# Queries laid out image by image, and denominators of a linear attention read by ScalarE

### Which function is being tuned?

```python
q, k, v = jnp.split(qkv, 3, axis=2)          # qkv and its aggregated copy: 2 x 128 channels each
q = jax.nn.relu(q); k = jax.nn.relu(k)
v = concatenate([v, ones], axis=2)           # one more row: it sums the keys
vk = jnp.einsum('bhds,bhes->bhde', v, k)
out = jnp.einsum('bhde,bhes->bhds', vk, q)
out = out[:, :, :-1] / (out[:, :, -1:] + 1e-15)
y = conv1x1(out, w_proj)                     # heads of 16 channels in layer 0, of 8 in layer 1
```

### Which lines change?

The two halves of qT are now written image by image: the copies out of PSUM read with a stride of 8 and write runs of 64 tokens per image. The output matmuls then read 128 neighbouring floats as their stationary tile. ScalarE reads the denominators (two activations per image, which add the small constant as a bias) between its copies; VectorE waits for them and inverts.

```diff
@@ -276,6 +276,7 @@
         w2proj = sb("w2proj", [P, P])
         b2proj = sb("b2proj", [P, P])
         eps5 = sb("eps5", [P, 1])
+        eps15 = sb("eps15", [P, 1])
         unused = sb("unused", [P, 1])
         insT = sb("insT", [P, 16])
         rmod = sb("rmod", [P, E8])
@@ -347,6 +348,7 @@
         half_added = sem("half_added")
         values_added = sem("values_added")
         bias_laid = sem("bias_rows_laid")
+        sums_taken = sem("denominators_taken")
         proj_ready = sem("proj_ready")
         ins_ready = sem("ins_ready")
         x_step = sem("x_step")
@@ -366,6 +368,14 @@
             first = half * P * B + b
             return buf[:, first:first + (P - 1) * B + 1:B]
 
+
+        def query_rows(i, s):
+
+            return qT[:, i].rearrange("p (b n) -> p b n", b=B)[:, :, s * (SEG // B):(s + 1) * (SEG // B)]
+
+        def by_image(p):
+
+            return p[:].rearrange("p (n b) -> p b n", b=B)
 
         def load_x(eng, piece):
             b = slice(2 * piece, 2 * piece + 2)
@@ -445,6 +455,7 @@
         def _(pool):
             pool.dma_start(pw[0][:], a["pw0"]).then_inc(dma["pw0"], 16)
             pool.memset(eps5[:], 1e-5).then_inc(eps_set, 1)
+            pool.memset(eps15[:], EPS_LIN).then_inc(eps_set, 1)
             pool.memset(G[:, :, 0:2 * B], 0.0).then_inc(pads_zeroed, 1)
             pool.memset(G[:, :, (HP - 2) * B:], 0.0).then_inc(pads_zeroed, 1)
             for s in range(2):
@@ -651,9 +662,10 @@
                     for h in range(HALF):
                         key = ("O", layer, HALF * b + h)
                         p = bank_for(key)
+                        t = HALF * b + h
                         for s in range(2):
                             n = P + heads
-                            ins = pe.matmul(p[:, s * n:(s + 1) * n], tile_tokens(qT[:, s], HALF * b + h),
+                            ins = pe.matmul(p[:, s * n:(s + 1) * n], qT[:, s, t * P:(t + 1) * P],
                                             M[layer][:, b, s], start=True, stop=True)
                         fills(ins, key)
                     if b >= 2:
@@ -1023,7 +1035,7 @@
                 for s in range(NS):
                     key = ("q", layer, s)
                     wait(act, filled(key))
-                    empties(copy(qT[:, 0, s * SEG:(s + 1) * SEG], ps(key)[:], relu=True), key)
+                    empties(copy(query_rows(0, s), by_image(ps(key)), relu=True), key)
                 act.wait_ge(pads_zeroed, 2)
                 for q in range(0, NQ, 2):
                     key = ("G", layer, q)
@@ -1037,20 +1049,33 @@
                     for s in range(0, NS, 2):
                         key = ("C", layer, c, s)
                         wait(act, filled(key))
-                        dst = qT[:, 1] if c == 0 else cm[:, c - 1]
-                        empties(copy(dst[:, s * SEG:(s + 1) * SEG], ps(key)[:], relu=c < 2), key)
+                        if c == 0:
+                            empties(copy(query_rows(1, s), by_image(ps(key)), relu=True), key)
+                        else:
+                            empties(copy(cm[:, c - 1, s * SEG:(s + 1) * SEG], ps(key)[:], relu=c < 2), key)
                 for b in range(B):
                     key = ("KVt", layer, b)
                     wait(act, filled(key))
                     v = ps(key)[:].rearrange("p (i h c) -> p i h c", i=2, h=HALF)
                     copy(ktm[:, 1, HALF * b:HALF * b + HALF], v[:, 0])
                     empties(copy(vtm[:, 1, HALF * b:HALF * b + HALF, 0:P], v[:, 1]), key)
-                for b in range(B):
-                    key = ("OT", layer, b)
-                    wait(act, filled(key))
-                    empties(copy(oT[:, :, b * SP:(b + 1) * SP], ps(key)[:].rearrange("p (s n) -> p s n", s=2)), key)
-
-            act.wait_ge(eps_set, 1)
+                heads = NH[layer]
+                for b in range(B + 2):
+                    if b < B:
+                        for h in range(HALF):
+                            key = ("O", layer, HALF * b + h)
+                            wait(act, filled(key))
+                            if b >= 2:
+                                wait(act, emptied(("O", layer, HALF * (b - 2) + h)))
+                            sums = ps(key)[:, 0:2 * (P + heads)].rearrange("p (s n) -> p s n", s=2)[:, :, P:P + heads]
+                            act.activation(den[:, b % 2, h, :, 0:heads], sums, ACT.Identity,
+                                           bias=eps15[:]).then_inc(sums_taken, 1)
+                    if b >= 2:
+                        key = ("OT", layer, b - 2)
+                        wait(act, filled(key))
+                        empties(copy(oT[:, :, (b - 2) * SP:(b - 1) * SP], ps(key)[:].rearrange("p (s n) -> p s n", s=2)), key)
+
+            act.wait_ge(eps_set, 2)
 
             def std(stage, s):
                 act.wait_ge(ln_var, stage * NS + s + 1)
@@ -1356,12 +1383,6 @@
                 def out_of(b, h):
                     return ps(("O", layer, HALF * b + h))[:, 0:2 * n].rearrange("p (s n) -> p s n", s=2)
 
-                def denominators(b):
-                    for h in range(HALF):
-                        wait(dve, filled(("O", layer, HALF * b + h)))
-                        ins = dve.tensor_scalar(den[:, b % 2, h, :, 0:heads], out_of(b, h)[:, :, P:n], EPS_LIN, None, ALU.add)
-                    return mark(ins)
-
                 def divided(b, inverted):
                     dve.wait_ge(dve_step, inverted)
                     if b >= 3:
@@ -1374,10 +1395,9 @@
                             ("O", layer, HALF * b + h))
 
                 for b in range(B):
-                    summed = denominators(b)
                     if b >= 1:
                         divided(b - 1, inverted)
-                    dve.wait_ge(dve_step, summed)
+                    dve.wait_ge(sums_taken, HALF * (layer * B + b + 1))
                     inverted = mark(dve.reciprocal(rden[:, b % 2, :, :, 0:heads], den[:, b % 2, :, :, 0:heads]))
                 divided(B - 1, inverted)
```

### What did one profiled run look like?

How to read it: one execution, slowest core, us unless ns; L and a number is a source line. 1 busy time by engine, 2 the same in 40 slices (tenths; PEclk the granted TensorE clock), 3 DMA queues, 4 the chain that set the end, 5 groups by cost and what they waited for, 6 DMA issues and landing times.

```text
span 587.5 us, 9212 instructions
## 1 busy us (share of the span) xinstructions
PE 549.6 (94%) x3538; PEld 489.2 (83%) x3538; DVE 342.0 (58%) x875; ACT 220.7 (38%) x453; POOL 158.7 (27%) x121
## 2 busy tenths in 40 slices
PE   4999999999999999979978877999979999999996
PEld 2799999985999999946867656899967788888896
DVE  6937743556457724675575896035667555555553
ACT  1750005024510023246575576731566123322212
POOL 2407757200058707206412553320100000000000
PEclk9999999999999999999995987999999999999999
DMA  9100021000000023020000000000000000000002
GB/s 308 33 15 2 1 85 52 1 1 0 2 1 1 1 77 120 19 73 2 0 1 1 1 1 2 0 1 1 1 2 0 2 1 1 1 1 1 1 1 73
DMA packets 9050, 12.99 MB, mean 22 GB/s; under 512 B 2688, under 2 KB 6912, under 8 KB 8752
## 3 DMA queue, kind: packets, MB, share of 16 engines
q1 hardware_dynamic: 7248, 11.48, 6.0%
q10 hardware_dynamic: 1696, 0.72, 0.4%
q0 software_dynamic: 64, 0.20, 0.1%
HBM read 11.35 MB, written 1.05 MB: 21 GB/s over the span
## 4 chain that ended last, share of the span: by engine, by line
PE 86%; DVE 7%; ACT 5%; issue 1%; DMA 1%; ACTq 0%; DVEq 0%
PE bank L594 18%; PE bank L946 10%; PE bank L685 7%; PE bank L687 7%; PE bank L686 7%; PE bank L656 5%; PE bank L557 4%; PE bank L563 3%; PE bank L886 3%; PE bank L631 2%; PE bank L920 2%; PE bank L541 2%; PE bank L607 2%; DVE X_tm L1596 2%; PE bank L582 2%
## 5 line engine op out<-in xcount | busy, mean ns | idle before, releaser
L422 POOL TENSOR_TENSOR ring<-band,pw 128x640 f32<-128x640 f32 x54 | 85.0, 1600 | 117.7 <-PE bank L594 100.4
L594 PE MATMUL bank<-ring,G 128*128 128x128 f32 x960 | 107.5, 275 | 0.0
L594 PEld LDWEIGHTS bank<-ring,G 128*128 128x128 f32 x960 | 107.4, 192 | 0.0
L1234 ACT ACTIVATE sil<-bank,b 128x512 f32<-128x512 f32 x64 | 43.7, 688 | 84.5 <-PE bank L687 84.4
L1713 DVE SCALAR_TENSOR_TENSOR act<-bank,b,sil 128x512 f32<-128x512 f32 x64 | 47.5, 750 | 33.9 <-ACT sil L1234 33.9
L422 DVE TENSOR_TENSOR ring<-band,pw 128x640 f32<-128x640 f32 x42 | 58.5, 1427 | 12.5 <-PE bank L594 12.5
L946 PEld LDWEIGHTS bank<-W,act 128*128 128x128 f32 x512 | 60.8, 192 | 2.6 <-issue 0.5
L946 PE MATMUL bank<-W,act 128*128 128x128 f32 x512 | 61.0, 275 | 0.0
L685 PE MATMUL bank<-xl,W1h 128*128 128x512 f32 x128 | 53.1, 415 | 0.0
L1723 DVE SCALAR_TENSOR_TENSOR X_tm<-bank,routing,X_tm 128x128 f32<-128x128 f32 x128 | 36.0, 345 | 28.0 <-PE bank L946 28.0
L686 PE MATMUL bank<-xh,W1l 128*128 128x512 f32 x128 | 50.6, 395 | 0.0
(11 more groups left out here) (229 smaller groups left out, 972.7 us busy)
## 6 DMA issues: line engine op xcount, KB each, us to landing
W1r<-in_W SPq DMA_DIRECT2D x8, 256.0 KB, 2.8
band<-in_band SPq DMA_DIRECT2D x4, 480.0 KB, 7.9
band<-in_band SPq DMA_DIRECT2D x1, 1920.0 KB, 7.8
W<-in_W SPq DMA_DIRECT2D x1, 1024.0 KB, 4.9
out<-fin SPq DMA_DIRECT2D x4, 256.0 KB, 2.2
x_in<-in_x ACTq DMA_DIRECT2D x2, 256.0 KB, 4.1
x_in<-in_x SPq DMA_DIRECT2D x2, 256.0 KB, 3.7
betw<-in_betw SPq DMA_DIRECT2D x1, 512.0 KB, 3.6
```

The lines of the kernel that those rows point to most:

```text
L422: return eng.tensor_tensor(ring[:, (layer * NG + g) % RING].rearrange("p k (c w) -> p k c w", c=GC), band[:, g].unsqueeze(2).to_broadcast( ...
L594: ins = pe.matmul(p[:, i * P:(i + 1) * P], G[:, g, kh * B:kh * B + P], ring[:, (layer * NG + g) % RING, kh], start=(kh == 0), stop=(kh == ...
L1234: empties(act.activation(sil[:, n % 2, f], ps(key)[:], ACT.Silu, bias=b1[:, e, f:f + 1]), key)
```

### How fast was the old version?

| | |
|---|---|
| time, median of 3 | 589.29 us (589.21 to 594.03) |
| span of the profiled execution | 587.5 us |
| TensorE busy | 549.6 us (94%) |
| VectorE busy | 342.0 us (58%) |
| ScalarE busy | 220.7 us (38%) |
| chain that ended last, TensorE's share | 86% |
| of it the output matmuls, L656 | 5% |
| output stage of layer 0, output stage of layer 1, first us on the chain | 109.12, 231.95 |
| ScalarE copy oT<-bank, 128x512, one | 0.60 us |
| VectorE den<-bank, 128x32 in layer 1, one | 0.19 us |
| mean granted TensorE clock | 0.974 of full speed |

### Did it help?

Run time went down by 2.9%.

The changed kernel takes 572.91 us (median of 4, 572.83 to 573.02), against 589.25 us before in the same comparison (median of 4). The ratio is 0.9714, 95% interval 0.9675 to 0.9752; the two medians alone give 0.9723. The spans of the two profiled executions are 587.5 and 571.1 us, 16.4 us apart.

A forecast was written before the change was run, and what follows sets the result against it. The prediction took TensorE's strided weight loads to bound both output stages of the linear attention. Passes were to give 7.7 + 7.4 = 15.1 us, with 0.5 us a layer allowed for lag: 574 us, range 571 to 579 us.

The forecast's parts named there:

- The main cause: Linear attention output stage, both layers: TensorE bound by weight loads, 334 ns at stride eight, 190 contiguous; 0.239 us a pass.
- The pace after: Output stages: passes fall from 0.239 to 0.118 and 0.125 us, taking away 7.7 and 7.4 us, together 15.1 us.
- The end of the stage: End of each output stage: 0.5 us a layer allowed for lag; the present 1 us stall should shrink.
- VectorE's room: Output stage, layer 1: VectorE takes 1.76 us an image with its denominators, becoming the limit; about 1.38 us without them.
- Its two reads an image: Output stage: ScalarE's two small reads take an estimated 0.2 us each; with a 0.60 us copy, near 1.0 us.
- The reordering copies: Copies reordering queries out of PSUM: strided reads may add some tenths of a us each, in stages with slack.
- contiguous against strided: Output matmuls: a contiguous stationary tile, instead of a stride of eight, returns passes to the pace of their columns.

### Why was the prediction right?

**The main cause.** In the output stage of the linear attention TensorE waited for its own weight loads. The queries were its stationary operand, read with a stride of eight floats; such a load took 334 ns and let one matmul pass through every 0.239 us. It was not the clock, which was granted in full over the stage (1.00), and not the number of columns: the kv product (tokens times the weights of keys and values), strided in the same way, also has a pass every 0.239 us, with 256 columns in place of 136. With the queries laid out image by image the load takes 190 ns and a pass 0.116 us in layer 0 and 0.122 us in layer 1. With the layout alone, and the denominators still on VectorE, the two stages fell from 19.13 and 19.18 us to 11.54 and 11.95 us, which is 14.8 of the 16.64 us that both parts bring. With the move to ScalarE alone and the strided layout, the kernel took 588.07 us, a ratio of 0.9968 to the kernel before, and the two stages gave 1.56 us.

**The pace after.** The prediction scaled the 0.112 us of passes with 129 columns by the number of columns, to 0.118 and 0.125 us, and so took 15.1 us off the passes. They gave 15.4 us. The step from the duration of a load to the pace of the stage held, because all 64 passes of each layer were on the chain and nothing else there took over.

**The end of the stage.** The prediction named the stall of a microsecond before the transposes of the last but one image and expected it to shrink, but it also set 0.5 us a layer aside for lag, and so gave nothing for it in the sum. This term was mis-sized: the stall vanished. VectorE used to divide each image behind the denominators of the next; now it divides at once. The transposes and the stall together gave 0.75 us in layer 0 and 0.49 us in layer 1. These 1.24 us are about what separates the predicted 574 us from 572.91 us.

**VectorE's room.** One step was wrong, and it did no harm only because the change takes the denominators off VectorE anyway. The prediction had VectorE as the limit in layer 1 if it kept the denominators, since the durations for one image add up to 1.76 us against TensorE's 1.42 us. The run with the layout alone shows VectorE at 1.42 us an image, TensorE's own pace: records of neighbouring instructions on VectorE overlap, and 0.54 + 0.38 + 0.75 us passed in 1.42 us. What the move to ScalarE brings is the order at the end of the stage, not throughput.

**ScalarE.** Its two reads an image were put at an estimated 0.2 us each, after VectorE's; they take 0.27 us in layer 0 and 0.29 us in layer 1. With its copy of 0.60 us that is under 1.2 us an image, below TensorE's 1.37 and 1.42 us, so the missed size changed nothing.

**The reordering copies.** The prediction allowed them some tenths of a microsecond each, in stages with room. They cost nothing: 597 ns on ScalarE and 692 ns on VectorE, before and after. A run that skipped the reordering and kept the contiguous tiles had output stages of 10.51 and 11.18 us, against 10.50 and 11.17 us with it.

**Where the slow load begins.** The prediction said contiguous against strided. That was wider than the cause. With the output matmuls reading other tiles of the same queries, the load took 196 ns at a stride of two floats and 328 ns at four, beside 190 ns contiguous and 334 ns at eight. The Trainium skill, in "SBUF — State Buffer", section "Door 1: The DMA port swizzle (why `[64,N]` ≈ `[32,N]`)", says that SBUF is read in lines of 16 bytes and that full bandwidth needs at least two hits in a line. By that rule two fp32 values a line at a stride of two are fast and one a line at a stride of four is slow, and the trace agrees at both points. The same note goes on to put the stride that is free at 4 fp32 values; here a stride of four cost 328 ns against 190 ns, and the measurement decides. The rule would also make strided transposes slow, and there the trace agrees only in part: the transposes of keys and values read cm with a stride of eight floats in 192 ns, against 141 ns for contiguous transposes, and their pace is 0.112 us against 0.109 us. So a load that doubles the pace is shown for matmuls in full fp32, with two passes each, and not for transposes. Why transposes lose so little was not tried and stays open.

### What carries over to other kernels?

Compare the mean weight load of every matmul group with that of a contiguous group; 334 ns beside 190 ns, on a group that never sits idle, is time to be had on the chain. Look at the granted clock first, since contiguous loads took 0.33 us too where it was 0.50. And look at the columns: with 136 of them a pass went from 0.239 to 0.116 us, but a pass of 256 columns would need about 0.22 us by the pace of the KV product (0.112 us for 129 columns; an estimate), so little of the 0.239 us could be had there. Move the stride to the copy that empties PSUM if its engine's read shows no cost for it, as here on ScalarE and VectorE. Small reads that an engine in series does for the next item, ahead of the long work for this one, can cost a stall at the end of a stage even where the engine has room; look at the last items, not only at the steady period.

### What did the runs show of the hardware?

- A full fp32 weight load of 128 columns takes 190 ns contiguous, 196 ns at a stride of two floats, 328 ns at four and 334 ns at eight; the passes follow every 0.116, 0.119, 0.235 and 0.239 us (136 columns, but 144 at the stride of four).
- With that stride of eight floats, passes of 136 and of 256 columns both follow every 0.239 us.
- A transpose's load with a stride of eight floats takes 192 ns, a contiguous one 141 ns; the transposes follow every 0.112 and 0.109 us.
- ScalarE and VectorE read 512 floats of PSUM at a stride of eight floats in the time of a contiguous read (597 and 692 ns).
- Three instructions of VectorE with 1.67 us of durations passed in 1.42 us when they followed each other without a wait.
- The window from 415 to 420 us, in an expert stage, had a granted clock of 1.00, 0.60 or 0.50 in the profiled executions of the kernel after, of the layout alone and of the contiguous tiles without reordering; the two dips cost 2.6 and 2.7 us. Contiguous weight loads took 0.33 us at 0.50 and 0.19 us at 1.00.
